# The last gates load during the last scan, the last comparisons go ahead of the sums, the last output leaves by tiles

### What is the reference?

```python
def ffn(x):
    h = silu(x @ w_gate) * (x @ w_up)                 # 512 -> 2048
    h = keep the 2 largest |h| of each 4 neighbours
    return h @ w_down

def mamba(x):
    xn = rmsnorm(x) * norm_w
    skip, u = xn @ W_skip.T, silu(conv4(xn @ W_in.T) + conv_b)      # 512 -> 1024
    delta = softplus(u @ Wd1.T @ Wd2.T + bd2)
    Bt, Ct = u @ WB.T, u @ WC.T                       # 16 states
    h[l] = exp(delta[l] * A) * h[l-1] + (delta[l] * u[l]) * Bt[l]
    y[l] = sum over states of h[l] * Ct[l]
    return ((y + u * W_D) * silu(skip)) @ W_out.T

x = x + 0.5 * ffn(layernorm(x))        # "G"
x = x + mamba(layernorm(x))            # "M"
x = x + 0.5 * ffn(layernorm(x))        # "F"
```

### Which lines change?

For the last sequence the second half's gates go into the first half of `delta`, and are loaded in the tick `middle + 4`, once the first gate has read that half. At the tick of the last quad's comparisons all three are issued on DVE ahead of the tick's other work, the sum of the previous quad's last `down` tile among it. The last output is stored in four tiles of 256 KB, each after its own `down` sum.

```diff
+        def gates_in(b, half):
+            return halves[0 if b == B - 1 else half]
...
-                    if tick == f_end:
+                    if tick == f_end and b == B - 1:
+                        for t in range(KD):
+                            wait_read(sp, ("down", 4 * plan.ffn_of["F", b] + 3, t))
+                            sp.dma_start(out[b][:, t, :], res[F_HOME[b]][:, t, :]).then_inc(sem["out_stored"], 16)
+                    elif tick == f_end:
                         for t in (KD - 2, KD - 1):
                             wait_read(sp, ("down", 4 * plan.ffn_of["F", b] + 3, t))
                         sp.dma_start(out[b], res[F_HOME[b]][:]).then_inc(sem["out_stored"], 16)
...
                     if tick == plan.middle[b] + 1:
                         sp.wait_ge(sem["skip_stored"], 16 * KE * (b + 1))
                         sp.wait_ge(sem["decay_ready"], UNITS * b + HALF)
-                        sp.dma_start(delta[:, halves[0], :], skip_dram[b][:, halves[0], :]).then_inc(sem["skip_loaded_0"], 16)
-                    if tick == STARTS[b + 1] + 1:
+                        sp.dma_start(delta[:, gates_in(b, 0), :], skip_dram[b][:, halves[0], :]).then_inc(sem["skip_loaded_0"], 16)
+                    if b == B - 1 and tick == plan.middle[b] + 4:
+                        sp.wait_ge(sem["gated_ready"], KE * b + HE)
+                        sp.dma_start(delta[:, gates_in(b, 1), :], skip_dram[b][:, halves[1], :]).then_inc(sem["skip_loaded_1"], 16)
+                    if b < B - 1 and tick == STARTS[b + 1] + 1:
                         sp.wait_ge(sem["decay_ready"], UNITS * (b + 1))
-                        sp.dma_start(delta[:, halves[1], :], skip_dram[b][:, halves[1], :]).then_inc(sem["skip_loaded_1"], 16)
...
-            for name, count in (("out_stored", B), ...
+            for name, count in (("out_stored", B - 1 + KD), ...
...
             def gate(b, half):
                 dve.wait_ge(sem["sum_ready"], UNITS * b + HALF * (half + 1))
                 dve.wait_ge(sem[f"skip_loaded_{half}"], 16 * (b + 1))
-                for e in range(HE * half, HE * half + HE):
-                    nc.vector.tensor_tensor(y[:, e, :], y[:, e, :], delta[:, e, :], ALU.mult).then_inc(sem["gated_ready"], 1)
+                for k in range(HE):
+                    e = HE * half + k
+                    nc.vector.tensor_tensor(y[:, e, :], y[:, e, :], delta[:, gates_in(b, half).start + k, :],
+                                            ALU.mult).then_inc(sem["gated_ready"], 1)
...
+                last = tick - 2 == plan.base[-1]
+                if last:
+                    for i in range(3):
+                        compare_with(len(plan.base) - 1, i)
                 begin(share(units, 0, 4))
                 for key in jobs:
...
-                if tick - 2 in plan.base:
+                if tick - 2 in plan.base and not last:
                     compare_with(plan.base.index(tick - 2), 0)
                     compare_with(plan.base.index(tick - 2), 1)
...
-                if tick - 2 in plan.base:
+                if tick - 2 in plan.base and not last:
                     compare_with(plan.base.index(tick - 2), 2)
```

More of the change, by code:

```diff
@@ L538, in _ @@
                         sp.wait_ge(sem["decay_ready"], UNITS * b + HALF)
-                        sp.dma_start(delta[:, halves[0], :], skip_dram[b][:, halves[0], :]).then_inc(sem["skip_loaded_0"], 16)
-                    if tick == STARTS[b + 1] + 1:
+                        sp.dma_start(delta[:, gates_in(b, 0), :], skip_dram[b][:, halves[0], :]).then_inc(sem["skip_loaded_0"], 16)
[3 more added lines that the diff above has]
+                    if b < B - 1 and tick == STARTS[b + 1] + 1:
                         sp.wait_ge(sem["decay_ready"], UNITS * (b + 1))
-                        sp.dma_start(delta[:, halves[1], :], skip_dram[b][:, halves[1], :]).then_inc(sem["skip_loaded_1"], 16)
-                        if b + 1 < B:
-                            sp.wait_ge(sem["input_ready"], UNITS * (b + 1))
-                            sp.dma_start(du[:, halves[1], :], u_dram[(b + 1) % 2][:, halves[1], :]).then_inc(sem["u_loaded_2"], 16)
+                        sp.dma_start(delta[:, gates_in(b, 1), :], skip_dram[b][:, halves[1], :]).then_inc(sem["skip_loaded_1"], 16)
+                        sp.wait_ge(sem["input_ready"], UNITS * (b + 1))
+                        sp.dma_start(du[:, halves[1], :], u_dram[(b + 1) % 2][:, halves[1], :]).then_inc(sem["u_loaded_2"], 16)
                     if b + 1 < B and tick == max(plan.out_at[b, 0] + KD, plan.tick_of_job["in", b + 1, KE - 1] + 6):
@@ L552, in _ @@
                         sp.dma_start(y[:, halves[0], :], u_dram[(b + 1) % 2][:, halves[1], :]).then_inc(sem["u_loaded_1"], 16)
-            for name, count in (("out_stored", B), ("x1_stored", B), ("skip_stored", B * KE), ("u_stored_0", 4 * (B - 1)),
+            for name, count in (("out_stored", B - 1 + KD), ("x1_stored", B), ("skip_stored", B * KE), ("u_stored_0", 4 * (B - 1)),
                                 ("u_stored_1", 4 * (B - 1)), ("bc_stored", B)):
```

### Where does the old version spend its time?

How to read it: one execution, slowest core, us unless ns; L and a number is a source line. 1 busy time by engine, 2 the same in 40 slices (tenths; PEclk the granted TensorE clock), 3 DMA queues, 4 the chain that set the end, 5 groups by cost and what they waited for, 6 DMA issues and landing times. The chain is left out here.

```text
span 3809.0 us, 39491 instructions
## 1 busy us (share of the span) xinstructions
PE 3433.8 (90%) x11823; PEld 2119.6 (56%) x11888; DVE 3165.3 (83%) x3560; ACT 1942.9 (51%) x2587; POOL 2601.0 (68%) x2069
## 2 busy tenths in 40 slices
PE   7999999999999999999988898888888899887688
PEld 5665556556655665556555665556454565554355
DVE  3546898788989899998998899988999999999722
ACT  4324656556455664556454665565455564544220
POOL 0005776767867779778787788778979788889600
PEclk9999999999999999999999999999999899999899
DMA  8656466656656575566644665547545556454232
GB/s 328 210 170 190 149 195 212 209 168 211 205 173 199 181 237 183 155 201 208 226 142 169 209 205 189 174 152 235 171 157 170 169 188 220 133 177 148 94 116 89
DMA packets 247139, 696.50 MB, mean 183 GB/s; under 512 B 27584, under 2 KB 27840, under 8 KB 237120
## 3 DMA queue, kind: packets, MB, share of 16 engines
q1 hardware_dynamic: 173200, 559.72, 42.3%
q10 hardware_dynamic: 73728, 134.25, 13.8%
HBM read 619.94 MB, written 76.55 MB: 183 GB/s over the span
## 5 line engine op out<-in xcount | busy, mean ns | idle before, releaser
L1181 POOL TENSOR_TENSOR db<-du,Bb 128x512 f32<-128x512 f32 x1024 | 1328.8, 1298 | 890.8 <-DVE decay L1064 556.7
L1192 POOL TENSOR_TENSOR y<-y,pr 128x512 f32<-128x512 f32 x1024 | 1351.2, 1320 | 102.0 <-DVE pr L1074 101.8
L1064 DVE TENSOR_TENSOR_SCAN decay<-decay,db 128x512 f32<-128x512 f32 x1024 | 1251.7, 1222 | 133.4 <-ACT decay L759 122.2
L759 ACT ACTIVATE decay<-delta,aneg 128x512 f32<-128x512 f32 x1024 | 700.5, 689 | 1183.7 <-DVE pr L1074 1181.2
L574 PE MATMUL main<-zhi,wunit 128*128 128x512 f32 x2048 | 933.1, 456 | 32.7 <-DVE zlo L996 29.6
L637 PE MATMUL side<-h,wdown 128*128 128x512 f32 x2048 | 932.6, 600 | 22.3 <-ACT sq L841 7.1
L575 PE MATMUL main<-zlo,wunit 128*128 128x512 f32 x2048 | 821.7, 401 | 0.0
L576 PE MATMUL main<-zhi,wunit 128*128 128x512 f32 x2048 | 820.4, 401 | 0.0
L1074 DVE TENSOR_TENSOR pr<-decay,Cb 128x512 f32<-128x512 f32 x1024 | 702.9, 686 | 29.7 <-issue 0.9
L637 PEld LDWEIGHTS side<-h,wdown 128*128 128x128 f32 x2048 | 389.8, 192 | 452.9 <-issue 406.2
L574 PEld LDWEIGHTS main<-zhi,wunit 128*128 128x128 f32 x2048 | 395.3, 193 | 204.6 <-issue 100.9
(11 more groups left out here) (87 smaller groups left out, 2675.1 us busy)
## 6 DMA issues: line engine op xcount, KB each, us to landing
wunit<-hl_dram SPq DMA_DIRECT2D x480, 512.0 KB, 4.0
wdown<-down_w_dram SPq DMA_DIRECT2D x256, 256.0 KB, 3.2
wmam<-mam_dram SPq DMA_DIRECT2D x128, 512.0 KB, 4.2
Bb<-bc_dram ACTq DMA_DIRECT2D x256, 256.0 KB, 4.1
Cb<-bc_dram ACTq DMA_DIRECT2D x256, 256.0 KB, 5.2
hl_dram<-wunit SPq DMA_DIRECT2D x32, 512.0 KB, 3.4
skip_dram<-skb SPq DMA_DIRECT2D x64, 256.0 KB, 4.1
delta<-skip_dram SPq DMA_DIRECT2D x16, 1024.0 KB, 6.3
```

The lines of the kernel that those rows point to most:

```text
L759: nc.scalar.activation(decay[u % BANKS][:], delta[:, e, :], ACT.Exp, scale=aneg[:, e, n:n + 1]).then_inc(sem["decay_ready"], 1)
L1064: nc.vector.tensor_tensor_scan(decay[u % BANKS][:], decay[u % BANKS][:], db[u % RING][:], 0.0, ALU.mult, ALU.add).then_inc(sem["state_read ...
L1181: nc.gpsimd.tensor_tensor(db[u % RING][:], du[:, e, :], Bb[m % ROWS][:], ALU.mult).then_inc(sem["input_ready"], 1)
L1192: nc.gpsimd.tensor_tensor(y[:, e, :], y[:, e, :], pr[u % RING][:], ALU.add).then_inc(sem["sum_ready"], 1)
```

### What were the times without the change?

| | us |
|---|---|
| median of 3 runs | 3804.15 |
| lowest, highest | 3804.01, 3807.2 |
| profiled execution, its own time | 3810.78 |
| its span in the trace | 3809.0 |
| PE busy | 3433.8 (90%) |
| DVE busy | 3165.3 (83%) |
| POOL busy | 2601.0 (68%) |
| ACT busy | 1942.9 (51%) |

### Did it help?

Change in run time: -0.32%.

The changed kernel takes 3794.39 us (median of 9 runs, 3783.93 to 3796.62) against 3805.07 us (9 runs, 3804.01 to 3809.36) before. The ratio is 0.9968, with a 95% interval of 0.9959 to 0.9977: 0.3% faster, 10.7 us by the medians. The forecast was 3794 us.

What follows compares the result with a forecast made beforehand. DVE was taken to bound the kernel up to the last scan's end, then one serial chain. Savings of 6.7 + 2.0 + 1.3 = 10.0 us led from 3804.15 to about 3794.1 us; predicted 3794 us, range 3789.5 to 3798.5.

Steps and rivals of the forecast that it cites:

- this step: At the last gate: with the gates resident, the gate follows the last sum at about 3595.5 us, 6.7 us less.
- what is saved there reaches the end: After the last scan: the kernel is one serial chain, so savings on it reach the end whole, 10.0 us in sum.
- The comparisons: Last FFN: comparisons ahead of the sum start at about 3778.15 instead of 3780.17 us, so TensorE starts 2.0 us earlier.
- The possible gain from a higher TensorE clock: TensorE's eleven matmuls after the comparisons: shorter idle may give a higher clock, up to 2 us more, not counted.
- The store: Kernel end: only the last tile's 256 KB store is left behind the last add, about 1.3 us less.
- The way it could have ended slower: Last scan: early 1 MB load delays weights, TensorE and DVE stall, scan ends some 12 us later, 3806 us; slower 0.05.

### Why was the prediction right, and which terms were off?

The main cause: the transfer of the last gates stood on the one chain that is left when the last scan has ended, and it no longer does. Before, 1 MB was fetched into the half of `delta` that the decays read to the end, and it was issued only at 3595.14 us, when the last sum was nearly done; DVE idled 7.54 us for it, and TensorE with it. Taken into the half that was free since the middle of the scan, it is there when the last sum ends: 8.07 us from the start of that sum to the gate became 1.29. The forecast was 6.7 us for this step, and the trace shows 6.78. With this edit alone the kernel took 3798.84 against 3804.16 us, ratio 0.9981 (0.9972 to 0.9990). The Trainium skill, "DMA: Bandwidth & Descriptors", section "Rules for kernel authors", has it as a rule to issue a DMA early and to wait on its semaphore late; this trace agrees, with 0.78 us of DVE idle in place of 7.54.

The tile was not all that held the transfer back. In the kernel before, the last decay, the last add of the seventh sequence, the store of its output and the load of the gates stand like this:

```profile
3589.93 0.69 ACT L759 ACTIVATE decay<-delta,aneg 128x512 f32<-128x512 f32 x1 [1.17 <-DVE pr L1074]
...
3593.99 0.68 DVE L1049 SCALAR_TENSOR_TENSOR res_g<-side,res_g 128x512 f32<-128x512 f32 x1
...
3594.75 0.34 SPq L523 DMA_DIRECT2D out_dram<-res_g  x1
3595.14 0.43 SPq L542 DMA_DIRECT2D delta<-skip_dram  x1
```

The last decay ended at 3590.62 us, and the load was issued 4.5 us later: in SyncE's program it stands behind the store, and the store waited for that add. It then took 6.98 us beside the store, where the early load takes 5.0. Right ahead of the store, behind a load of weights that SyncE issued at 3592.01 us, it could have gone at about 3592.4. By an estimate from these two durations it would have landed at 3597.4 to 3599.4 instead of 3602.12 us, 3 to 5 of the 6.78 us without another tile. No run tested this.

As forecast, what is saved there reaches the end: from the last gate to the last magnitude of the last FFN it takes 175.23 us before, 175.25 after, and 175.58 with this edit alone. No new wait took its place there.

The comparisons: forecast were 2.0 us, by starting at the last magnitude instead of behind a sum that waits for TensorE. DVE now starts them 0.66 us behind the start of the magnitude instead of 2.72: 2.06 us. The possible gain from a higher TensorE clock was named with up to 2 us and left out of the sum. It came, but small: behind the shorter idle time the eleven matmuls took 4.22 instead of 4.81 us, and 0.74 us in all went from the stretch behind the comparisons.

The store was the term that was mis-sized. The forecast took 1.3 us, from 2.6 us that loads of 256 KB need; stores of 256 KB land after 2.0 us, and the end came 1.93 us sooner behind the last add (5.02 to 3.09). Traffic beside the loads is not the reason: the last of them in the kernel before, with no other transfer under way, needed 2.6 us too. Here a store's duration could not be read from a load of the same size. With the comparisons and the stores alone the kernel took 3800.02 us, ratio 0.9988 (0.9979 to 0.9997).

So the sum forecast was 10.0 us, the traces show 11.5 from the same instruction on, and the medians 10.7. The four differences (0.1 at the gate, 0.1 at the comparisons, 0.6 at the store, 0.7 for the term left out) make up the 1.5 us. That 3794.39 us lies within 0.4 us of the forecast of 3794 is in part luck: the changed kernel's own nine runs spread over 12.7 us, and the median before is 3805.07 us over nine runs where the forecast started from 3804.15, over three.

The way it could have ended slower, the early megabyte delaying weights in the stretch that DVE bounds, did not occur: the second half of the last scan lasts 157.06 us with the early load and 157.03 without. It was not a near miss either. With three early megabytes in place of one, traffic over the 20 us around them was 249 instead of 144 GB/s, and the next load of weights landed after 6.8 instead of 3.5 us. Still the half lasted 157.02 us, and the time was 3790.75 us, not over that of the changed kernel. So the prefetch of the weights had at least these 3.3 us of slack. TensorE was busy for 12.7 us of the 20 with no, one or three early megabytes, and DVE for 19.84.

### What carries over to other kernels?

At the end of a kernel look for the point from which only one chain is left, and for every transfer that sits on it: here taking one off was worth 6.78 us, nearly the 6.98 us that it took, while in a stretch that DVE bounds the same megabyte cost nothing that the trace shows. Look for two reasons why it is late: a destination that is still read, for which another tile of the same size may already be free, and its place behind other transfers in the program of the engine that issues it. Where executions drift by more than the effect, cut both traces at the same instructions and compare stretches, and leave the total to the medians.

### What was not expected of the hardware?

The first gate of the last sequence, up to which the work is the same in all five kernels, started between 3425.13 and 3437.12 us: 12 us of spread, more than the whole effect. From that instruction on, stretches repeat to a few tenths of a us (the second half of the scan between 156.99 and 157.06).

The shorter idle time of TensorE changed its clock in one place and not in the other. Windows of the changed kernel (columns as in the windows above): the idle time and the start of the output projection, then its rest, then the idle time and the matmuls at the comparisons.

```profile
3587.50:3591.80 4.30, 0.03 (x1) 0.06 (x1) 3.49 (x6) 0.00 (x0) 2.52 (x2) 0.77 0.42 145
3591.80:3596.80 5.00, 5.00 (x6) 2.12 (x7) 1.63 (x3) 0.00 (x0) 0.00 (x0) 0.52 0.73 243
3596.80:3608.10 11.30, 11.30 (x27) 4.75 (x25) 2.07 (x3) 0.00 (x0) 0.00 (x0) 1.00 0.00 0
3768.20:3770.70 2.50, 0.06 (x2) 0.13 (x3) 2.50 (x4) 0.00 (x0) 0.00 (x0) 1.00 0.37 105
3770.70:3774.90 4.20, 4.20 (x11) 1.40 (x10) 2.21 (x4) 0.00 (x0) 0.00 (x0) 0.60 0.00 0
```

And of the kernel before, the start of the projection and the matmuls at the comparisons:

```profile
3603.00:3608.10 5.10, 5.05 (x7) 2.19 (x8) 1.71 (x3) 0.00 (x0) 0.00 (x0) 0.52 0.00 0
...
3784.20:3789.00 4.80, 4.79 (x11) 1.45 (x10) 2.08 (x3) 0.00 (x0) 0.00 (x0) 0.52 0.00 0
```

The projection had 11.08 us of idle ahead of it before and 4.31 after, and starts at a granted clock of 0.52 both times, nearly all of it at the lower level of 1.2 GHz, so it takes 16.36 and 16.37 us. At the comparisons the clock was still full through the shorter idle time of 2.44 us and fell only in the matmuls behind it: 0.60 on the mean there, against 0.52 before, and the eleven matmuls took 0.59 us less.
